# Normalising a head's sums on GpSimd, and an earlier place for VectorE's evacuations

**Profile.** How to read it: one execution, slowest core, us unless ns; L and a number is a source line. 1 busy time by engine, 2 the same in 40 slices (tenths; PEclk the granted TensorE clock), 3 DMA queues, 4 the chain that set the end, 5 groups by cost and what they waited for, 6 DMA issues and landing times.

```text
span 615.5 us, 20895 instructions
## 1 busy us (share of the span) xinstructions
PE 568.5 (92%) x9462; PEld 474.8 (77%) x9462; DVE 527.0 (86%) x666; ACT 469.4 (76%) x362; POOL 97.5 (16%) x163
## 2 busy tenths in 40 slices
PE   2899988997999999899999999999699899998997
PEld 2466548997999999899999999999699555543443
DVE  4879799899999999999999999999994699994221
ACT  2879899999999999999999999999700246765000
POOL 2534069021010000000000310001000033340000
PEclk9789998999999999999999999999899999998999
DMA  8967561110220222201101101201006000001212
GB/s 308 373 250 298 216 225 7 68 71 2 71 70 3 71 71 71 70 26 48 70 18 57 70 18 57 70 10 65 2 32 247 1 0 2 2 2 39 82 72 83
DMA packets 16377, 51.04 MB, mean 83 GB/s; under 512 B 5152, under 2 KB 5408, under 8 KB 13216
## 3 DMA queue, kind: packets, MB, share of 16 engines
q1 hardware_dynamic: 15904, 49.70, 22.0%
q10 hardware_dynamic: 384, 0.00, 0.0%
HBM read 45.36 MB, written 4.33 MB: 81 GB/s over the span
## 4 chain that ended last, share of the span: by engine, by line
ACT 39%; PE 27%; DVE 22%; issue 8%; DMA 3%; POOL 1%; ACTq 0%; DVEq 0%; POOLq 0%
ACT region L547 37%; PE bank L1123 9%; PE bank L1017 6%; DVE region L834 5%; DVE region L826 5%; PE bank L1106 4%; PE bank L1110 2%; DVE sums L844 2%; DMA region<-in_adj 2%; PE bank L1183 2%; DVE region L962 1%; DVE region L973 1%; DVE lnst L977 1%; DVE sums L857 1%; PE bank L1039 1%
## 5 line engine op out<-in xcount | busy, mean ns | idle before, releaser
L1106 PE MATMUL bank<-vparts,region 128*128 128x132 f16 x4096 | 369.1, 222 | 22.1 <-DVE sums L844 17.2
L1106 PEld LDWEIGHTS bank<-vparts,region 128*128 128x128 fp8e4 x4096 | 365.9, 97 | 25.0 <-issue 24.9
L1110 PE MATMUL bank<-vparts,adjT 128*128 128x66 f16 x4096 | 368.7, 193 | 0.4 <-issue 0.4
L1110 PEld LDWEIGHTS bank<-vparts,adjT 128*128 128x128 fp8e4 x4096 | 364.9, 98 | 0.0
L547 ACT ACTIVATE region<-s1row,sharps 128x2048 fp8e4<-128x2048 f32 x181 | 343.5, 1988 | 4.2 <-DMA s1row<-s_rows 4.2
L834 DVE TENSOR_TENSOR region<-region,adjT 128x2048 uint32<-128x2048 uint32 x64 | 146.5, 2290 | 4.0 <-ACT region L547 2.7
L826 DVE TENSOR_SCALAR region<-s1row,negs 128x2048 uint8<-128x2048 f32 x75 | 97.2, 1307 | 0.0
L1123 PE MATMUL bank<-region,adjT 128*128 128x512 f16 x256 | 57.9, 387 | 2.2 <-ACT region L618 2.2
L454 POOL COPY vparts<-wvals 128x64 f16<-128x64 f16 x16 | 15.6, 977 | 254.7 <-PE bank L1110 254.7
L844 DVE TENSOR_REDUCE sums<-bank 128x198 f32<-128x396 f32 x96 | 46.7, 513 | 10.3 <-PE bank L1110 10.3
L1123 PEld LDWEIGHTS bank<-region,adjT 128*128 128x128 fp8e4 x256 | 25.2, 100 | 32.9 <-ACT region L618 2.7
(11 more groups left out here) (140 smaller groups left out, 516.5 us busy)
## 6 DMA issues: line engine op xcount, KB each, us to landing
region<-in_adj SPq DMA_DIRECT2D x8, 2048.0 KB, 9.9
s1row<-s_rows SPq DMA_DIRECT2D x16, 1024.0 KB, 4.7
s1row<-in_x SPq DMA_DIRECT2D x4, 1024.0 KB, 7.1
region<-in_x SPq DMA_DIRECT2D x4, 1024.0 KB, 9.3
out_x<-s1row SPq DMA_DIRECT2D x16, 256.0 KB, 2.0
region<-in_L_gnn_W_seq SPq DMA_DIRECT2D x1, 1024.0 KB, 5.6
vparts<-in_L_gnn_W_out SPq DMA_DIRECT2D x1, 1024.0 KB, 11.0
vparts<-in_L_gnn_weight SPq DMA_DIRECT2D x1, 1024.0 KB, 6.4
```

What stands on the lines that cost most here:

```text
L1106: pe.matmul(acc_bank(head, b)[:, q * HC:(q + 1) * HC], masks[:, head % SLOTS, key, tile], vparts[:, head % 2, key, :], start=key == 0 and ...
L1110: ins = pe.matmul(acc_bank(head, b)[:, q * HC + 2 * C:(q + 1) * HC], adjT8[:, key, tile], vparts[:, head % 2, key, 2 * C:HC], start=False, ...
```

**Starting point.**

| | before |
|---|---|
| median of 3 runs | 615.04 us (613.77 to 615.94) |
| the profiled execution's own time | 617.34 us, span 615.5 us |
| PE busy | 568.5 us (92%) |
| DVE busy | 527.0 us (86%) |
| ACT busy | 469.4 us (76%) |
| POOL busy | 97.5 us (16%) |
| ACT masks, L547 | 181 of 1988 ns, 343.5 us |
| DVE masking by the adjacency, L834 | 64 of 2290 ns, 146.5 us |
| TensorE's idle time before L1106, for DVE's sums at L844 | 17.2 us |

**Task.**

```python
seq = (x @ W_seq).reshape(N, H, DH)
score1 = jnp.einsum('nhd,d->hn', seq, a1)
score2 = jnp.einsum('nhd,d->hn', seq, a2)
scores = leaky_relu(score1[:, :, None] + score2[:, None, :], negative_slope=0.2)
scores = scores + (1.0 - adj)[None, :, :] * MASK_VAL
attn = softmax(scores, axis=-1)
hidden = jnp.einsum('hij,jhd->ihd', attn, seq).reshape(N, D_IN)
hidden = elu(hidden @ W_out + b_out)
...
output = adj @ quantise(relu(quantise(h) @ quantise(weight)))   # second layer, scales left out
```

**Change tried.** GpSimd makes the product of a head's sums with the reciprocals for heads 0 to 14 (`normalise`), right after its copy of the next weight columns; VectorE keeps it for head 15. VectorE waits with the next sums until GpSimd has read the last. The evacuations of head h-1 stand at groups 1 and 2 of head h, where they stood at groups 2 and 3. Head h+1's values are staged at the end of head h, where head h's were staged after its own first group. Head 1 has 11 masks on ScalarE instead of 12, and VectorE makes five.

```diff
--- before.py
+++ after.py
@@ -76,7 +76,7 @@
     assert N % (4 * P) == 0 and NT == 16 and NB == -(-NT // QB)
 
     def act_share(h, g):
-        return ACT_OF[h % 2][g] if h else ACT_FIRST[g]
+        return ACT_OF[h % 2 if h > 1 else 0][g] if h else ACT_FIRST[g]
 
     def act_tiles(h, g):
         return range(g * JG, g * JG + act_share(h, g))
@@ -448,10 +448,19 @@
                 pool.wait_ge(weights_made, 5)
 
             weight_columns()
+            def normalise(h):
+
+                pool.wait_ge(comb_add, h + 1)
+                pool.wait_ge(rden_done, h + 1)
+                pool.tensor_tensor(seqh[:, :, h, 0:DH], comb[:, :, 0:DH],
+                                   rden[:].unsqueeze(2).to_broadcast([P, NT, DH]), ALU.mult).then_inc(r_free, 1)
+
             for h in range(H):
                 if h >= 2:
                     pool.wait_ge(mask_free, (h - 1) * UG)
                 pool.tensor_copy(weights[:, h % 2, :, :, DH], wvals[:, :, h, :]).then_inc(weights_in, 1)
+                if h:
+                    normalise(h - 1)
                 if h == 0:
                     layer2_scalars()
                 if h == 1:
@@ -857,12 +866,15 @@
                 dve.tensor_tensor(part, part, uvals[:, tiles, h, :].unsqueeze(3).to_broadcast([P, count, 2, C]), ALU.mult
                                   ).then_inc(comb_mul, 1)
                 dve.wait_ge(comb_mul, n)
+                if 0 < h < H - 1 or (h and tiles.start == 0):
+                    dve.wait_ge(r_free, h)
                 dve.tensor_tensor(comb[:, tiles], part[:, :, 0, :], part[:, :, 1, :], ALU.add).then_inc(comb_add, 1)
                 dve.wait_ge(comb_add, n)
                 dve.reciprocal(rden[:, tiles], comb[:, tiles, DH]).then_inc(rden_done, 1)
-                dve.wait_ge(rden_done, n)
-                dve.tensor_tensor(seqh[:, tiles, h, :], comb[:, tiles, 0:DH],
-                                  rden[:, tiles].unsqueeze(2).to_broadcast([P, count, DH]), ALU.mult).then_inc(r_free, 1)
+                if h == H - 1:
+                    dve.wait_ge(rden_done, n)
+                    dve.tensor_tensor(seqh[:, tiles, h, :], comb[:, tiles, 0:DH],
+                                      rden[:, tiles].unsqueeze(2).to_broadcast([P, count, DH]), ALU.mult).then_inc(r_free, 1)
 
             links_staged = [0]
 
@@ -901,20 +913,20 @@
                     if h == 0 and g == 0:
                         dve.wait_ge(adjT_lo, NP)
                         dve.wait_ge(adjT_hi, NP)
-                    if h and g >= 2:
-                        for b in (3 * g - 6, 3 * g - 5):
+                    if h and g in (1, 2):
+                        for b in (3 * g - 3, 3 * g - 2):
                             evacuate(h - 1, b)
                     adjacency(h, g)
-                    if h and g >= 2:
-                        evacuate(h - 1, 3 * g - 4)
+                    if h and g in (1, 2):
+                        evacuate(h - 1, 3 * g - 1)
                     if h == 0 and g == 0:
                         dve.wait_ge(seqp_ready, NT)
                         dve.wait_ge(seq_done, NT)
                         stage_values(0, slice(MOST, NT))
-                    if h and g == 0:
-                        stage_values(h, slice(0, NT))
                 if h:
                     combine(h - 1, slice(0, NT))
+                if h + 1 < H:
+                    stage_values(h + 1, slice(0, NT))
                 if h == 1:
                     wout_peak()
                 if h == 2:
```

**Effect.** The edit cost 2.5% of the run time.

The changed kernel takes 629.98 us (median; 629.34 to 631.66) against 615.01 us: a ratio of 1.0249, 95% interval 1.0221 to 1.0277. It is 15 us slower. The profiled execution took 631.66 us, with a span of 629.9 us.

A forecast was written before the change was run, and what follows sets the result against it. The prediction took VectorE to bound the attention's steady part, with ScalarE close behind. Its terms, -10.4 + 1.3 - 3 + 2 + 3 = -7.1 us, gave 608 us, range 602.5 to 613.5.

The forecast's parts named there:

- has most of a head's time for: GpSimd, each head: its 128x512 product, whose one operation of that size took 3.3 us, should make no engine wait.
- The removed product: VectorE, where it has no slack: fifteen full-width products of 691 ns leave, 10.4 us less.
- the contention: GpSimd's product beside VectorE's staging: the two slow each other by 0.2 us per head, 3 us more.
- The new order: Previous head's sums taken at second and third group: TensorE follows VectorE more closely, about 3 us less lag.
- The start of the heads: Head 1: one added VectorE mask, 1.3 us, and a wait for head 0's first bank, 2 us.
- the extra mask: Head 1: one mask added to VectorE, 1.3 us more.
- head 0's first bank: Head 1: VectorE comes to the sums before TensorE has finished this bank, 2 us more.
- The named rival: GpSimd's product stretches VectorE operations by over 0.69 us, or delayed ScalarE becomes the bound: about 619 us; slower, chance 0.07.
- its lead: ScalarE: second weight's sum of squares starts later, may hold it some 7 us; its lead should cover that.

**Why the prediction was wrong.**

The forecast was 608 us, 7 us faster, with 7% for slower; it came out 15 us slower.

- **Main cause, missed: GpSimd's queue.** The step that failed was that GpSimd "has most of a head's time for" the product, "so no one should wait". That weighed the engine's busy time and not what stood in line behind the late product. In heads 9 and 11 a reduction over partitions stands behind it and then the copy of the weight columns that TensorE needs for the next head. The copy came so late that TensorE stood idle for 8.4 and 11.5 us. With only these two copies moved ahead of the reductions the kernel took 613.3 us, with the reductions moved ahead of the product 613.4 us, both instead of 630.0. So the queue cost some 16.6 us, more than the whole loss.
- **What a gap cost.** TensorE had slack in its share of time, so a gap might have been thought cheap. But VectorE takes its sums from TensorE's banks; it ran on and then idled 6.0 and 12.1 us. The granted clock was part of it: 0.50, the 1.2 GHz level, from 340 to 345 us after the idle stretch before, and again behind the second gap, against 1.00 (2.4 GHz) in all windows of 24 us from 119 to 335 us. The Trainium skill's page "TensorE: Matmul & The Clock Gate" (Part 1: The HAM clock gate) says that the clock is gated by how busy the array has been. By that rule, the trace agrees.
- **Much of the delay is not recorded work.** From the product's start to the copy's end it took 17.1 and 23.7 us. In each of the two stretches there are two pauses of 5.8 to 6.2 us, 12.0 and 12.2 us together, in which GpSimd ran nothing the profile shows. The trace has a record MODIFY_POOL_CONFIG for each pause, at 324.0, 330.1, 377.0 and 383.1 us, within 1.1 us of its start. What fills the pause itself no run here shows. The Trainium skill's page "GPSIMD Engine Reference" (2.1 Instruction dispatch) puts the first call to freshly loaded code at an invisible 6 us or so; the size agrees with these pauses. The kernel before had such pauses too (6.97 us behind the first reduction), but its copies had 14.9 and 4.9 us to spare.
- **The removed product was sized right and the contention was not.** Taken from VectorE: 0.69 us per head, 10.4 us in all, as forecast. Given back: I allowed 0.2 us per head, 3 us in all, for GpSimd and VectorE slowing each other. It was 0.95 in a middle head, where the two multiplies that stage the next head's values went from 1.28 to 2.08 us and the cast behind them from 0.69 to 0.84, and 12.9 us over all heads. With the product cut to one tile of 16 (the values of the others left unnormalised), and the queue left as it was, the kernel took 619.6 us, 10.4 us less than the change. So the move of the product was worth nothing: with it undone and the rest of the change kept the kernel took 609.9 us, against 613.4 us with it on GpSimd and the reductions ahead of it, the intervals just overlapping.
- **The new order was right in direction, low in size.** The lag of TensorE behind VectorE at the last head fell by 5.0 us (14.8 to 9.8), where I had forecast 3. The start of the heads was forecast 3.3 us later, 1.3 us for the extra mask and 2 us of waiting for head 0's first bank. It was 1.7 us earlier (head 0's reciprocals at 129.52 us against 131.20). The wait for the bank did not appear in the changed kernel (0.33 and 0.49 us in two of its variants), and VectorE's waits for ScalarE's masks fell from 2.7 to 0.4 us. Counted from the first masking, the six kernels with the new order were 0.9 to 1.7 us earlier.
- **The sum with the measured terms.** -10.4 + 12.9 - 5.0 - 1.7 comes to -4.2 us without the queue. The kernel with the reductions moved ahead was 2.5 us faster than the one before by the medians (613.4 against 615.93 us measured beside it) and 0.6%, or 3.7 us, by the ratio of the runs (0.994). So up to 2 us of the sum stay unexplained.
- **The named rival was half right.** It had the time on the slower side, by contention above 0.69 us per head or by ScalarE waiting for late GpSimd results. The contention was above 0.69 us, but the excess costs VectorE only 0.2 us per head. ScalarE did wait for the mean, 15.5 us, but its lead paid for it: with a wait of 16.5 us and the copies on time there was no loss, and VectorE waited for masks 0.4 us in all. The late result that mattered was another.

The 12.9 us of contention are close to the 15 us of the loss, and so looked like its cause; the runs that mended the queue and left the contention alone show that they are not.

**What to carry to other kernels.**

Before giving work to an engine with time to spare, list what stands behind it in that engine's queue, when each of those results is needed and by whom. Here an operation that waits for a late result made everything behind it late, the rare long items above all; put them ahead of it. An operation moved between VectorE and GpSimd is a saving only if what runs beside it is not stretched by as much: compare the durations of its new neighbours with and without it. Where the profile attributes a wait to nothing, or to an operation that the waiter doesn't need, it can belong to another semaphore; look for what ended just before the waiter started.

**What the runs showed of the hardware.**

- **VectorE and GpSimd held each other up, as the rows look by whole operations.** With GpSimd's product started at 253.09 us, the VectorE multiply already running took its usual 0.63 us and the next one 1.53 us, ending 0.55 us after the product. The product took 1.30 us there, and 1.05 us at 484.84 us, where VectorE was idle beside it. With VectorE's old order put back, a mask that started 0.30 us behind the product (180.55 against 180.25 us) took 1.83 us instead of 1.28, and the product its 1.05. At 253 us of that trace a mask had started ahead of the product: the mask took 1.20 us, the product 1.88, and the masking behind them 3.02 instead of 2.29. In these rows whichever started first kept its usual time. The Trainium skill's page "SBUF — State Buffer" (SBUF: two separate sides) describes a shared port pair that one of the two holds for a whole instruction while the other blocks, for VectorE operations with two SBUF inputs too; by that rule, the trace agrees.
- **GpSimd was faster at this product than its earlier operations suggested.** It took 1.28 us in the mean for 128x512 with two inputs, where the only row of that size before was 3.33 us for one input. That row stood beside four VectorE masks (83.88 us, 1.59 us each, where later ones take 1.28), so it may have been held up itself; no run shows it alone. So the product was short, and it was still the wrong one to wait behind.
